# A graph-attention and mixture-of-experts kernel on one Trainium2 core: key groups in units 1 to 12, y on ScalarE, two more weight blocks turned on TensorE, twelve more first turns

## The chip, the cores and the metric

One core of one Trainium2 chip runs the whole program. The metric is the device time of one execution in microseconds; lower is better. The engines' names in the rows are PE (TensorE, with PEld for its weight loads), DVE (VectorE), ACT (ScalarE), POOL (GpSimd) and SP (SyncE, which only starts DMAs).

## What is computed

```python
x = x + gnn(layernorm(x))            # x is 384 x 1024
x = x + ffn(layernorm(x))
# gnn:
q = x @ wq.T + bq;  k = x @ wk.T + bk;  v = x @ wv.T + bv
q2 = q @ wiq.T + biq;  k2, v2 likewise       # 16 heads of 64
mask = full((384, 384), -inf); mask[src, dst] = softplus(w)[edge_type - 1]   # 6144 edges, the last one wins
out = softmax(q2 @ k2.T / 8 + mask) @ v2 @ wo.T + bo
# ffn: 8 experts of 704, the last four masked out, two chosen for each row
```

## The kernel before

Each product is made of three fp16 products: the weights and the activations are split into a high and a low half, and hi x hi, hi x lo and lo x hi are added. So each 128 x 1024 block of weights must be scaled, split and turned before TensorE can use it.

The change is in the first part, the outer stage, in which q, k and v are made. It has 24 units (4 rounds `it` of 6, `k` = 0 to 5); unit u = 6 it + k makes 128 rows of q, k or v from weight block u with 24 matmuls of 128 x 384 (L771). Two ways lead a block to TensorE:

- Through the DMA: ScalarE writes the high half from `raw` to `wn` (L1262, shown as `xn<-raw`, as `wn` lies in xn), VectorE the low half (L1600), and SP starts one DMA transpose of both (L455, shown as `w<-xn`), once the product of block u - 3 is done. Then SP reloads the slot of `raw` (L461).
- On TensorE: eight turns of fp32 pieces into banks 0 and 1 (L801), from which ScalarE and VectorE make the halves (L1250, L1588). `on_pe` says which blocks go so: every third (k % 3 == 2), and blocks 0 and 1 of the first round.

`w_ahead(it, k)`, called on ScalarE and VectorE at the head of unit u, splits the block of unit u + 3, and for k % 3 == 0 also that of unit u + 2 (turned). TensorE turns block u + 2 at the head of unit u (`turn_ahead`).

After a unit's product ScalarE writes the high half of the result (L1296, `y_part`). VectorE computes the same result in fp32 as y (L1651, its own `y_part`), and then the low half, y minus the high half (L1657). TensorE may write an accumulator again in unit u only when ScalarE and VectorE have read it in unit u - 2 (`y_hi`, `y_ready` in `outer_unit`).

Between the units the edges are brought into a mask. For each of 12 groups of 4 x 128 edges TensorE spreads the keys (`key_turns`, L783), VectorE finds edges that a later one replaces (`compare_keys`, L1667 to L1676), and GpSimd writes the values to two mask arrays in DRAM with four indirect DMAs (L671). `keys_per_unit` says how many groups stand behind each unit: before, one each in four of six units, through unit 17. When all are written, GpSimd reads both arrays back (L679); the attention joins them later (L1795). The arrays are filled first from `negmask`, which VectorE makes in `edge_values` (L1679 to L1698) along with the values. VectorE calls this ahead of its y of unit 0.

Behind the outer stage stands the inner stage (q2, k2, v2 with the attention, L771, L911), whose blocks 24 and up all go through the DMA, then wo, the gate and the experts. The first instructions on TensorE are `WARM_UP` = 24 turns of the identity with no use for their result (L790).

The order of the work is written out by hand: each engine has its own program, and semaphores tie them.

## Time and profile before

| | us |
|---|---|
| median of 3 runs | 520.75 |
| lowest and highest | 519.88, 526.56 |
| the profiled execution | 522.88 |
| its span | 521.1 |

The span is the time from the first to the last instruction of the profiled execution, and 1.8 us of that execution lie around it. Times in the rows count from the span's start. A matmul's end is modelled, and matmuls overlap, so the distance from the start of one to the start of the next is what it costs.

### The profile page before, as it was taken

To read this page: it belongs to the slowest core of one execution; us is meant where nothing else is said; L and a number is where in the kernel's file an instruction comes from. 1 tells how busy PE (TensorE), PEld (TensorE's weight loads), DVE (VectorE), ACT (ScalarE), POOL (GpSimd) and SP (SyncE) were. 2 spreads that over 40 slices of the span, in tenths; PEclk is the share of its full clock that TensorE was granted. 3 is DMA by queue.
4 is the path that set the end of the run, shared out by engine and by line. 5 is a ranking of instruction groups with operands and counts; after the bars stand their busy time and mean duration, and the time that the engine had idled before them with its cause. 6 is when DMAs were issued, how large, how long until landed. Compare 5 with 4: busy or idle time off the path is not lost.

```text
span 521.1 us, 12424 instructions
## 1 busy us (share of the span) xinstructions
PE 485.6 (93%) x4668; PEld 372.6 (71%) x4668; DVE 379.2 (73%) x834; ACT 268.9 (52%) x465; POOL 123.4 (24%) x147
## 2 busy tenths in 40 slices
PE   7889999996999999999988999969999999999986
PEld 6656666663767776777768999637888778888862
DVE  6598888863567777776777558987776766766777
ACT  3623333332587777777776313343554655555651
POOL 6057777750101010010042000311010010000550
PEclk8989999998999999999999999999999999999999
DMA  7689989999999787776887943296889699878833
GB/s 287 254 208 202 199 208 192 213 164 267 255 265 221 163 195 190 192 176 169 192 207 150 187 140 113 59 300 195 241 254 249 204 288 294 239 206 242 289 144 121
DMA packets 165363, 108.54 MB, mean 208 GB/s; under 512 B 108836, under 2 KB 150084, under 8 KB 165320
## 3 DMA queue, kind: packets, MB, share of 16 engines
q1 hardware_dynamic: 158560, 92.81, 71.1%
q0 software_dynamic: 5280, 11.70, 7.3%
q10 hardware_dynamic: 1480, 3.44, 1.9%
q8 instruction: 28, 0.46, 0.4%
q14 instruction: 15, 0.12, 0.1%
HBM read 75.14 MB, written 7.10 MB: 158 GB/s over the span
## 4 chain that ended last, share of the span: by engine, by line
PE 60%; DVE 16%; issue 10%; ACT 8%; DMA 4%; ACTq 1%; DVEq 1%; SPq 0%
PE bank L771 22%; PE bank L1141 13%; PE bank L1155 7%; PE bank L968 6%; DVE xn L1600 3%; DMA w<-xn 2%; PE bank L911 2%; PE bank L893 2%; ACT xn L1262 2%; PE bank L745 1%; DVE pt L1580 1%; ACT w L1404 1%; PE bank L801 1%; ACT y L1347 1%; PE bank L1203 1%
## 5 line engine op out<-in xcount | busy, mean ns | idle before, releaser
L771 PE MATMUL bank<-xt_hi,w 128*128 128x384 f16 (+1 forms) x416 | 98.8, 320 | 8.3 <-DMA w<-xn 4.4
L1141 PE MATMUL bank<-xn,w 128*128 128x224 f16 x800 | 95.3, 259 | 1.4 <-DVE kt_hi L2052 1.2
L1141 PEld LDWEIGHTS bank<-xn,w 128*128 128x128 f16 x800 | 76.6, 98 | 3.2 <-DVE kt_hi L2052 2.1
L1831 DVE SCALAR_TENSOR_TENSOR w<-raw,w 128x1024 f16<-128x1024 f32 x45 | 56.1, 1250 | 16.9 <-ACT w L1404 16.7
L771 PE MATMUL bank<-xt_lo,w 128*128 128x384 f16 (+1 forms) x208 | 65.5, 321 | 0.0
L1600 DVE SCALAR_TENSOR_TENSOR xn<-raw,xn 128x1024 f16<-128x1024 f32 x46 | 56.5, 1228 | 11.8 <-ACT xn L1262 11.6
L771 PEld LDWEIGHTS bank<-xt_hi,w 128*128 128x128 f16 x416 | 40.5, 100 | 33.3 <-DMA w<-xn 4.8
L671 POOL DMA_INDIRECT edge_mask<-val,place x48 | 57.0, 1188 | 21.2 <-issue 12.2
L1404 ACT ACTIVATE w<-raw 128x1024 f16<-128x1024 f32 x45 | 47.1, 1053 | 27.7 <-PE bank L1141 25.7
L1262 ACT ACTIVATE xn<-raw 128x1024 f16<-128x1024 f32 x46 | 48.4, 1052 | 4.2 <-DMA w<-xn 3.8
L1141 PE MATMUL bank<-negmask,w 128*128 128x224 f16 x160 | 41.5, 259 | 0.0
L1324 ACT ACTIVATE probs<-masked,negmax 128x384 f32<-128x384 f32 x48 | 29.5, 614 | 22.2 <-DVE negmax L1735 20.7
L911 PE MATMUL bank<-w,vt_hi 128*128 128x128 f16 x384 | 35.2, 219 | 0.0
L771 PE MATMUL bank<-kt_hi,w 128*128 128x384 f16 x128 | 34.8, 326 | 0.0
L771 PE MATMUL bank<-qt_hi,w 128*128 128x384 f16 x128 | 34.8, 326 | 0.0
L911 PE MATMUL bank<-w,vt_lo 128*128 128x128 f16 x192 | 33.6, 219 | 0.0
L714 POOL DMA_INDIRECT keyb<-normed_rows,tok x10 | 11.4, 1136 | 82.6 <-PE bank L1125 75.9
L911 PEld LDWEIGHTS bank<-w,vt_hi 128*128 128x128 f16 x384 | 29.7, 98 | 1.1
L1667 DVE SCALAR_TENSOR_TENSOR same<-bank,edge,later_than 128x512 f16<-128x512 f32 (+3 forms) x48 | 23.6, 548 | 7.9 <-PE bank L783 7.9
L1319 ACT ACTIVATE pt<-bank 128x384 f16<-128x384 f32 x48 | 23.1, 482 | 11.9 <-PE bank L745 11.7
L771 PEld LDWEIGHTS bank<-xt_lo,w 128*128 128x128 f16 x208 | 20.6, 99 | 11.7 <-issue 1.0
L1155 PE MATMUL bank<-w,vt_hi 128*128 128x512 f16 (+1 forms) x120 | 27.5, 379 | 0.3 <-DVE w L2064 0.3
(270 smaller groups left out, 1012.8 us busy)
## 6 DMA issues: line engine op xcount, KB each, us to landing
raw<-in_L_ffn_w SPq DMA_DIRECT2D x62, 512.0 KB, 4.7
raw<-in_L_gnn_wq SPq DMA_DIRECT2D x8, 512.0 KB, 4.5
raw<-in_L_gnn_wk SPq DMA_DIRECT2D x8, 512.0 KB, 3.9
raw<-in_L_gnn_wv SPq DMA_DIRECT2D x8, 512.0 KB, 4.2
raw<-in_L_gnn_wiq SPq DMA_DIRECT2D x8, 512.0 KB, 4.4
raw<-in_L_gnn_wik SPq DMA_DIRECT2D x8, 512.0 KB, 4.4
raw<-in_L_gnn_wiv SPq DMA_DIRECT2D x8, 512.0 KB, 4.5
raw<-in_L_gnn_wo SPq DMA_DIRECT2D x8, 512.0 KB, 4.4
```

What stands on the lines that cost most here:

```text
L671: pool.indirect_dma_start(mask_dram[c], bass.IndirectOffsetOnAxis(ap=place[:, b:b + 1], axis=0), val[:, b:b + 1], None).then_inc(mask_writ ...
L771: mm = pe.matmul(acc, w[wi][:, k, :], act[ai][:, k, :], start=(k == 0 and wi == 0 and ai == 0), stop=(k == KD - 1 and wi == 1))
L911: mm = pe.matmul(acc[:, cols], proj["v"][ai][:, k, cols], wb[2][wi][:, k, :], start=(k == 0 and ai == 0 and wi == 0), stop=(k == KD - 1 an ...
L968: mm = pe.matmul(dst, ot[ai][:, k, P * t:P * (t + 1)], wo_room[b][:, wi, k, :], start=(b % 4 == 0 and k == 0 and ai == 0 and wi == 0), sto ...
L1141: mm = pe.matmul(bank[which][:, 0:CAP], w[wi][:, k, :], xe[ai][:, k, :], start=(k == 0 and wi == 0 and ai == 0), stop=(k == KD - 1 and wi ...
L1155: mm = pe.matmul(out_bank[2 * st + half][0:rows_, :], ht[j % 2][hi_][:, P * st:P * st + rows_], w[wi][:, 512 * half:512 * (half + 1)], sta ...
L1262: act.activation(wn[k % 3][:, 0, :], raw[k][:], ACT.Copy, scale=W_SCALE).then_inc(w_hi, 1)
L1324: act.activation(probs[k % 3][:], masked[k % 2][:], ACT.Exp, scale=-1.0, bias=negmax[:, k:k + 1], accum_out=rowsum[:, k:k + 1]).then_inc(p ...
L1404: act.activation(wb[b][0][:].rearrange("p k c -> p (k c)"), raw[slot][:], ACT.Copy, scale=W_SCALE).then_inc(f_hi, 1)
L1600: dve.scalar_tensor_tensor(out=wn[k % 3][:, 1, :], in0=raw[k][:], scalar=W_SCALE, in1=wn[k % 3][:, 0, :], op0=ALU.mult, op1=ALU.subtract). ...
L1667: ins = dve.scalar_tensor_tensor(out=same16[:, at:at + width], in0=score_bank[n % 2][:, P * j:4 * P], scalar=edge[:, 3, b:b + 1], in1=late ...
L1831: dve.scalar_tensor_tensor(out=wb[b][1][:].rearrange("p k c -> p (k c)"), in0=raw[slot][:], scalar=W_SCALE, in1=wb[b][0][:].rearrange("p k ...
```

## The change

- `keys_per_unit`: one key group behind each of the units 1 to 12, in place of four in six units through unit 17.
- ScalarE makes y (the fp32 result) as well as the high half, right behind it; VectorE's `y_part` is gone. ScalarE waits for VectorE's low half of unit u - 2 before it writes y.
- `on_pe` takes two more blocks: block 4 (it 0, k 4) and block 22 (it 3, k 4), the fifth and the twenty-third. They are turned at the head of units 2 and 20, and SP starts no transpose for them.
- `edge_values` is cut in two: `edge_base` (the softplus values, the key offsets, the base of the mask) stands in unit 1, and the edges' values behind its low half. GpSimd waits for `values_ready` before the first indirect DMA. The copy of `edge[:, 2]` stands ahead of the work on blocks 1 and 2.
- `WARM_UP` is 36. Two loops in the device's program (ScalarE's over rounds 1 and 2, TensorE's over round 3 alone) are written out.

```diff
-            return outer and (k % 3 == 2 or (isinstance(it, int) and it == 0 and k < 2))
+            return outer and (k % 3 == 2 or (it == 0 and k < 2) or (it in (0, 3) and k == 4))
...
-        keys_per_unit = [[0, 1, 1, 0, 1, 1], [0, 1, 1, 0, 1, 1], [0, 1, 1, 0, 1, 1]]
+        keys_per_unit = [[0, 1, 1, 1, 1, 1], [1, 1, 1, 1, 1, 1], [1, 0, 0, 0, 0, 0]]
...
-        WARM_UP = 24
+        WARM_UP = 36
...
+            pool.wait_ge(values_ready, 1)
             for s in range(GROUPS // 2):
...
             def turn_ahead(it, k):
                 if k % 3 == 0:
                     weight_turns(it, k + 2)
+                elif on_pe(it, k + 2, True) and k == 2:
+                    weight_turns(it, k + 2)
...
-            with pe.Fori(KEY_ROUNDS, 4) as it:
+            for it in range(KEY_ROUNDS, 4):
...
-                    y_part(it, k, n, bias[:, n, ds(2 * it + i, 1)], proj["qkv"[n]][0][:, 2 * it + i, :],
-                           6 * it + (k + 1), W_BACK)
-            outer_round(0)
-            with act.Fori(1, 3) as it:
+                    b = bias[:, n, ds(2 * it + i, 1)]
+                    y_part(it, k, n, b, proj["qkv"[n]][0][:, 2 * it + i, :], 6 * it + (k + 1), W_BACK)
+                    if not (isinstance(it, int) and 6 * it + k < 2):
+                        act.wait_ge(y_split, 6 * it + (k - 1))
+                    act.activation(ybuf[k % 2][:], acc_bank[k % 2][:, 0:N], ACT.Identity, bias=b, scale=W_BACK
+                                   ).then_inc(y_ready, 1)
+            for it in range(4):
                 outer_round(it)
-            outer_round(3)
...
             dve.tensor_copy(edge[:, 3, :], acc_bank[1][:, 192:192 + NB]).then_inc(edge_step, 1)
+            dve.tensor_copy(edge[:, 2, :], acc_bank[1][:, 128:128 + NB]).then_inc(edge_step, 1)
             layer_norm_lo(0, 0, 2)
             w_turned_lo(0, 1)
             w_part(0, 2, True)
-            dve.tensor_copy(edge[:, 2, :], acc_bank[1][:, 128:128 + NB]).then_inc(edge_step, 1)
...
             def outer_unit(it, k):
                 n, i = k // 2, k % 2
-                y_part(it, k, bias[:, n, i:i + 1] if isinstance(it, int) and it == 0 else bias[:, n, ds(2 * it + i, 1)],
-                       ybuf[k % 2][:], W_BACK, 6 * it + (k + 1))
                 y_lo(6 * it + (k + 1), 6 * it + (k + 1), ybuf[k % 2][:], proj["qkv"[n]][0][:, 2 * it + i, :],
...
-                    if it == 0 and k == 0:
-                        edge_values()
+                    if it == 0 and k == 1:
+                        edge_base()
                     for _ in range(keys_per_unit[it][k]):
                         compare_keys(c)
                         c += 1
                     outer_unit(it, k)
+                    if it == 0 and k == 1:
+                        edge_values()
```

TensorE at the end of unit 1, before (L771 the product, L783 the keys, L801 the turns of a weight block):

```order
L771 MATMUL bank<-xt_hi,w 128x384
L783 MATMUL bank<-ends,ends_mul 128x128 x4
L771 MATMUL bank<-xt_hi,w 128x384 [waits y_ready,y_hi,w_lo]
L771 MATMUL bank<-xt_lo,w 128x384
L771 MATMUL bank<-xt_hi,w 128x384 x2
```

and now (the same at L776, L788 and L806):

```order
L776 MATMUL bank<-xt_hi,w 128x384
L788 MATMUL bank<-ends,ends_mul 128x128 x4
L806 MATMUL bank<-ident,raw 128x128 [waits w_lo,raw_in4]
L806 MATMUL bank<-ident,raw 128x128 x7
L776 MATMUL bank<-xt_hi,w 128x384 [waits y_ready,y_hi,w_lo]
```

Block 4's turns stand between the keys of group 0 and the product of unit 2.

ScalarE from the split of block 3 on, before (L1262 the high half of a block that the DMA turns, L1250 of one turned on TensorE, L1296 the high half of a result):

```order
L1262 ACTIVATE xn<-raw 128x1024 [waits raw_in3,bias_ready]
L1296 ACTIVATE qt_hi<-bank,bias 128x384 [waits mm_done]
L1262 ACTIVATE xn<-raw 128x1024 [waits raw_in4]
L1296 ACTIVATE qt_hi<-bank,bias 128x384 [waits mm_done]
L1296 ACTIVATE kt_hi<-bank,bias 128x384 [waits mm_done]
```

and now (L1269, L1257 and L1303 are the same lines, L1314 is y):

```order
L1269 ACTIVATE xn<-raw 128x1024 [waits raw_in3,bias_ready]
L1303 ACTIVATE qt_hi<-bank,bias 128x384 [waits mm_done]
L1314 ACTIVATE y<-bank,bias 128x384
L1257 ACTIVATE w<-bank 128x512 [waits w_turned,mm_done]
L1257 ACTIVATE w<-bank 128x512 [waits w_turned]
L1303 ACTIVATE qt_hi<-bank,bias 128x384 [waits mm_done]
L1314 ACTIVATE y<-bank,bias 128x384
```

y of units 0 and 1 is ScalarE's, and block 4 is taken from the banks.

VectorE from the split of block 3 to the first key comparison, before (L1681 to L1697 is `edge_values`, L1651 y, L1657 the low half of a result, L1667 the comparison):

```order
L1600 SCALAR_TENSOR_TENSOR xn<-raw3,xn 128x1024 [waits w_hi,mask_step]
L1681 SCALAR_TENSOR_TENSOR nsoft<-etw,sp_c 128x4 [waits soft_step]
...
L1697 SCALAR_TENSOR_TENSOR negmask<-ident,nsoft,off_diag 128x128 [waits fill_ready]
L1697 SCALAR_TENSOR_TENSOR negmask<-ident,nsoft,off_diag 128x128 x2
L1651 TENSOR_SCALAR y0<-bank2,bias 128x384 [waits y_hi]
L1657 TENSOR_TENSOR qt_lo<-y0,qt_hi 128x384 [waits y_hi,y_ready]
L1600 SCALAR_TENSOR_TENSOR xn<-raw4,xn 128x1024 [waits w_hi]
L1667 SCALAR_TENSOR_TENSOR same,later<-bank4,edge,later_than 128x512 [waits keys_turned]
```

and now (L1609, L1658, L1597, L1682 to L1691 and L1668 are the same in turn):

```order
L1609 SCALAR_TENSOR_TENSOR xn<-raw3,xn 128x1024 [waits w_hi,mask_step]
L1658 TENSOR_TENSOR qt_lo<-y0,qt_hi 128x384 [waits y_hi,y_ready]
L1597 SCALAR_TENSOR_TENSOR w1<-bank0,w1 128x512 [waits w_half]
L1597 SCALAR_TENSOR_TENSOR w1<-bank1,w1 128x512 [waits w_hi]
L1682 SCALAR_TENSOR_TENSOR nsoft<-etw,sp_c 128x4 [waits soft_step]
...
L1691 SCALAR_TENSOR_TENSOR negmask<-ident,nsoft,off_diag 128x128 [waits fill_ready,mask_step]
L1691 SCALAR_TENSOR_TENSOR negmask<-ident,nsoft,off_diag 128x128 x2
L1668 SCALAR_TENSOR_TENSOR same,later<-bank4,edge,later_than 128x512 [waits keys_turned]
```

The low half of unit 0 now stands ahead of all the edges' work, which follows block 4.

## Rows read from the trace of the kernel before

**Rows 1.** The page, part 1: busy us, share of the span, instructions.

```profile
PE 485.6 (93%) x4668; PEld 372.6 (71%) x4668; DVE 379.2 (73%) x834; ACT 268.9 (52%) x465; POOL 123.4 (24%) x147
```

**Rows 2.** Waits from 0 to 130 us: us in total, times, longest.

```profile
PE bank L771 <- DMA w<-xn: 4.4, 1, 4.4
...
POOL edge_mask L671 <- DVE place L1676: 5.4, 4, 1.4
```

**Rows 3.** Timeline of PE, units 1 to 3: start, length, instruction, idle before.

```profile
19.99 1.04 PE L801 MATMUL bank<-ident,raw 128*128 128x128 f32 x8
22.81 0.32 PE L771 MATMUL bank<-xt_hi,w 128*128 128x384 f16 x1 [1.78 <-DVE edge L1640]
...
26.71 0.39 PE L783 MATMUL bank<-ends,ends_mul 96*128 96x128 f16 x4
29.18 0.36 PE L771 MATMUL bank<-xt_hi,w 128*128 128x384 f16 x1 [2.09 <-DVE y L1651]
...
34.76 0.39 PE L783 MATMUL bank<-ends,ends_mul 96*128 96x128 f16 x4
34.98 1.04 PE L801 MATMUL bank<-ident,raw 128*128 128x128 f32 x8
35.87 0.33 PE L771 MATMUL bank<-xt_hi,w 128*128 128x384 f16 x1
```

**Rows 4.** Windows of 10 us: busy of each engine, then clock, DMA share, GB/s.

```profile
30.00:40.00 10.00, 10.00 (x60) 6.13 (x59) 9.26 (x28) 2.64 (x5) 6.31 (x13) 0.86 0.78 213
...
120.00:130.00 10.00, 7.91 (x41) 4.40 (x42) 3.00 (x4) 2.58 (x3) 0.00 (x0) 0.83 1.03 310
```

**Rows 5.** Timeline of PE around unit 22.

```profile
117.35 0.33 PE L771 MATMUL bank<-xt_hi,w 128*128 128x384 f16 x1
122.09 0.50 PE L771 MATMUL bank<-xt_hi,w 128*128 128x384 f16 x1 [4.42 <-DMA w<-xn]
...
127.21 0.49 PE L771 MATMUL bank<-xt_hi,w 128*128 128x384 f16 x2
```

**Rows 6.** Timeline of DVE, units 2 and 3.

```profile
35.19 0.75 DVE L1667 SCALAR_TENSOR_TENSOR same<-bank,edge,later_than 128x512 f16<-128x512 f32 x1 [0.53 <-PE bank L783]
...
37.47 0.61 DVE L1651 TENSOR_SCALAR y<-bank,bias 128x384 f32<-128x384 f32 x1
...
38.59 1.28 DVE L1588 SCALAR_TENSOR_TENSOR w<-bank,w 128x512 f16<-128x512 f32 x2
...
40.92 0.61 DVE L1651 TENSOR_SCALAR y<-bank,bias 128x384 f32<-128x384 f32 x1
```

**Rows 7.** Tile w on SP, the transpose of block 3: ns, start, and us to landing.

```profile
L455 SPq DMA_TRANSPOSE w<-xn x1: 1975/1975/1975, 25.9 to 25.9; - x1
DMA to landing us min/median/max: 4.7/4.7/4.7
```

**Rows 8.** The page, part 6: us to landing (median) of all transposes.

```profile
w<-xn SPq DMA_TRANSPOSE x39, 5.6
```

**Rows 9.** Tile w on SP, the transpose of block 22.

```profile
L455 SPq DMA_TRANSPOSE w<-xn x1: 4559/4559/4559, 110.2 to 110.2; - x1
DMA to landing us min/median/max: 11.8/11.8/11.8
```

**Rows 10.** Tile w on SP, the transpose of block 24.

```profile
L455 SPq DMA_TRANSPOSE w<-xn x1: 7986/7986/7986, 117.8 to 117.8; - x1
DMA to landing us min/median/max: 10.0/10.0/10.0
```

**Rows 11.** Timeline of POOL: both reads of the mask.

```profile
110.55 0.81 POOL L679 DMA_DIRECT2D negmask<-edge_mask  x1
115.32 0.78 POOL L679 DMA_DIRECT2D keyb<-edge_mask  x1 [3.96 <-DMA edge_mask<-val,place]
```

**Rows 12.** Timeline of PE, the first product of inner unit 24.

```profile
131.28 0.33 PE L771 MATMUL bank<-qt_hi,w 128*128 128x384 f16 x1
```

**Rows 13.** Window of 1 us at the start, columns as in rows 4.

```profile
9.00:10.00 1.00, 1.00 (x6) 0.65 (x5) 0.96 (x3) 0.67 (x2) 0.44 (x2) 0.50 0.61 169
```

45 lines of the change are left out of this document (22 added, 23 removed).

## The prediction

> **What bounds the kernel now.** I read the page's busy times first. The reader is to see one engine far ahead of the rest: TensorE is busy 93% of the span, VectorE 73%, ScalarE 52% [rows 1]. So an edit pays where TensorE waits, or where its clock has fallen, and the work of other engines costs only where TensorE comes to wait for it. Next the waits of the first 130 us: TensorE stood 4.4 us for the transpose of a weight block, and GpSimd 5.4 us in all for places of edges [rows 2]. Then TensorE's timeline, which shows three stalls in the outer stage. Ahead of unit 1 it waits for VectorE's copy of the edge types, ahead of unit 2 for VectorE's y of unit 0 [rows 3], and ahead of unit 22 for the DMA [rows 5]. Last the windows: the granted clock averages 0.86 in the window behind the second stall and 0.83 in the one with the third [rows 4]. The upper level is 2.4 GHz, the lower 1.2 GHz; TensorE had stood idle just before each fall.
>
> Four prices come from these rows. A unit's 24 matmuls cost 26.71 - 22.81 = 3.90 us, a key group 34.98 - 34.76 = 0.22, a turned block 35.87 - 34.98 = 0.89 [rows 3]. On VectorE a comparison with its places costs 37.47 - 35.19 = 2.28, y and the low half 38.59 - 37.47 = 1.12, and the low parts of two weight blocks 40.92 - 38.59 = 2.33, so 1.17 for one [rows 6].
>
> **The first stall.** The product of unit 1 waits for `edge_step` 2. Before, that copy stood behind the low halves of blocks 1 and 2; now it stands ahead of both. Block 2's turns begin at 19.99 and cost 0.89, so the product can start at 20.88 in place of 22.81 [rows 3]: 1.93 us. Nothing else is late, as block 1 is split before TensorE gets there.
>
> **The second stall.** Unit 2 waits for y of unit 0, which VectorE made only behind `edge_values`. Now ScalarE makes it in unit 0, behind the high half. Without the wait the product would follow the keys at 26.71 + 0.22 = 26.93, and it began at 29.18, so 2.25 us go. The stall also brought the clock down: that unit took 34.76 - 29.18 = 5.58 against 3.90 [rows 3], 1.68 more. Together 3.93.
>
> Next is late: block 3, whose transpose started at 25.9 and landed 4.7 later, at 30.6 [rows 7]. The new order starts unit 1 at 20.88, the keys at 24.78, block 4's turns at 25.00, unit 2 at 25.89, keys and block 5's turns by 30.90: block 3 is there 0.3 early. Block 4 could not come by the DMA in this order, since its split would follow that of block 3.
>
> **The third stall.** Block 22's transpose was issued at 110.2 and took 11.8 us to land [rows 9], beside the first read of the mask, issued at 110.55, and the second at 115.32 [rows 11]. Unit 22 would have begun at 117.35 + 0.16 = 117.51 and began at 122.09; it lasted to 127.37 (the second of the two matmuls that start at 127.21), 5.28 against 3.90 [rows 5]. So 4.58 + 1.38 = 5.96 us, and turning the block on TensorE takes it all away.
>
> **What is added on TensorE.** Two more turned blocks, 2 x 0.89 = 1.78, all on the path. The keys cost the same wherever they stand. Twelve more first turns fill the idle time ahead of the first activations. The clock was at its lower level in the turns that followed [rows 13], but ScalarE's work sets the pace there until 15.7. I count 0 and bound it by 0.5 either way: 0.3 us of turns too many, or a turn that ScalarE no longer waits for. Written-out loops: 0, as no gap stands at their ends.
>
> **What is added on VectorE and ScalarE.** Three units now hold three comparisons, three low halves and three split blocks on VectorE. Of the 1.12, y takes 0.61 [rows 6], leaving 0.51. So 3 x (2.28 + 0.51) + 3 x 1.17 = 11.9 us, against TensorE's 3 x 3.90 + 3 x 0.22 + 0.89 = 13.25. VectorE keeps up with 1.4 to spare; with y still on it, it would need 13.7. ScalarE was busy 2.64 of 10 us [rows 4] and takes over some 0.6 a unit, so it stays under half. Its new wait, for the low half of unit u - 2, queues behind it the splits of later blocks; by this working that low half is there 2.5 us or more early in every unit.
>
> The narrow place is the start. VectorE has block 4's low half at about 27.4, the base of the mask at 29.0, comparison and low half of unit 1 at 31.8, the values at 33.0, those of unit 2 at 35.8, and blocks 5 and 6 at 38.1. With the median landing of 5.6 [rows 8] block 6 is there at 43.7, and unit 6 wants it at 44.15; block 7 lands at about 48.3 with 48.27 wanted. I take 0.3 us of wait, from 0 to 1.5 (an estimate: twice the spread between 4.7 and 5.6, less the slack).
>
> **What block 24 does.** Its transpose went out at the end of unit 21, at 117.8, and took 10.0 us [rows 10]; unit 24 began at 131.28 [rows 12], so it was hidden behind the very stall that goes. Now it is issued at 117.8 - (1.93 + 3.93 - 0.89) + 0.89 + 0.3 = 114.0 and wanted at 131.28 - 10.04 + 0.3 = 121.5: 7.5 us. The mask's reads come earlier too. GpSimd starts some 0.5 later, as the base is later, and loses its 5.4 us of waits for places [rows 2], less four issue gaps of 0.3. So the reads go out 3.7 us earlier, at about 106.8 and 111.6, and the second again stands 2.4 us ahead of block 24. What is gone from the queues is block 22. Bounds: 0 with the median of 5.6, and 2.5 with 10.0, plus 1.4 if the clock falls. I take 0.4, nearer to the median.
>
> The trace has transposes of 4.7, 5.6, 10.0 and 11.8 us to landing [rows 7 to 10], so what else is in flight decides. The Trainium skill (Advanced Engine Details and Errata, X-Bar Transpose) says that transposes on this chip are as fast as regular DMAs; by that rule block 24 would never be late and the sum would be 0.4 higher. The long landings beside the mask's reads are why I don't count on it.
>
> **The sum.** 1.93 + 3.93 + 5.96 - 1.78 = 10.04, less 0.3 and 0.4, makes 9.3 us. The profiled execution of 522.88 becomes 513.6; it stands 2.1 above the median of the runs, 520.75, which becomes 511.5, or 1.8% less. Behind the outer stage all is as it was and moves forward with it. About 2% (10.4 us) is what a measurement can tell from no change.
>
> **Rivals.**
> - Block 24 is late. The second read and the loads are in flight as before, and block 24 again takes 10.0. Then 2.5 of wait and 1.4 of slow clock stand ahead of unit 24: a gain of 10.04 - 0.3 - 3.9 = 5.8, so 514.9. For it: the same 2.4 us between read and transpose. Against: one transpose fewer. Chance 0.18.
> - The third stall's time is given back. The DMA engines are at a share of 1.03 in that window [rows 4]; if they are what bounds the first inner units, these cannot move up, and only the start's gain and a little more remain: 1.93 + 3.93 - 1.78 + 0.7 = 4.8, so 516.0. Against it: the DMA moved 310 GB/s there while TensorE stood, a backlog that comes from two 11 us reads and soon ends. Chance 0.1.
> - All goes well and more. No wait at blocks 6, 7 and 24, and the first turns give 0.5: 10.5, so 510.2. Chance 0.12.
> - Slower than before: the queue's congestion passes on to inner blocks 24, 25 and 26, each landing after 11.8 as block 22 did. Block 24 lands at 125.8, 4.3 late, block 25, issued when SP is free again at about 122.5, 3.3 late, block 26 the same, and each stall brings 1.4 us of slow clock: 10.9 + 4.2 = 15.1 lost against 9.7 gained, so 526.2. It decides from the second late block on. Against it: the transposes behind block 24 found the reads landed, and they will again. Chance 0.03.
> - The change doesn't do what it says: VectorE falls behind and TensorE waits once in three units. It needs 1.4 us more per three units than worked out. Chance 0.03, gain 5, 515.8.
>
> **How the numbers follow.** The forecast has the remaining 0.54, with its own range of 509.8 to 513.5. Adding the first three rivals and half a microsecond of spread in the runs gives 508.8 to 516.5. Faster by over 2% means under 510.3: about half of the good rival and a quarter of the forecast, 0.2. Slower: 0.02. The rest, 0.78, is within 2%.
>
> **What would show it.** In the new profile TensorE has no idle time between 20.9 and unit 22 but for some tenths at units 3, 6 and 7, and the clock reads 1.00 from 13 to 130 us. Unit 1 starts at 20.9, unit 2 at 25.9, unit 6 at 44.2, unit 24 at about 121.9. The mask's reads start near 107 and 112. VectorE's low half of unit 1 stands near 31.8. A stall of over 1 us ahead of unit 24 says rival one; stalls every third unit say the last; unit 24 on time but the attention no earlier says the second.

## The result, and the profile after

| | before | after |
|---|---|---|
| median of 4 runs, us | 523.39 | 515.64 |
| lowest and highest | 519.88, 526.56 | 514.31, 517.5 |
| the profiled execution, its span | 522.88, 521.1 | 514.31, 512.6 |

The ratio is 0.9886, 95% interval 0.9837 to 0.9935: faster by 1.1%, which is within the 2% that counts as no change. The forecast was 511.5 us, 1.8% less. The time lies inside the range given, but 4.1 us above the forecast, and the forecast's own ratio, 0.9822, lies outside the interval. The profiled pair differs by 8.6 us, where the working said 9.3; the medians differ by 7.75, and the ratio, times 523.4, is 6.0. Of the 4.1 us above the forecast, 2.6 are the start that it was counted from (520.75 against 523.39) and 1.5 the gain (9.3 against 7.75). Much of what follows is about why these four numbers are not one. (The ratios and their intervals leave disturbed executions out; the medians don't.)

The page of the changed kernel, part 1 (answers to [rows 1]):

```profile
PE 486.4 (95%) x4696; PEld 374.6 (73%) x4696; DVE 364.9 (71%) x812; ACT 279.9 (55%) x491; POOL 117.8 (23%) x147
```

VectorE lost 14 us of work, ScalarE took 11. Waits of the changed kernel from 0 to 130 us, which answer to [rows 2]:

```profile
POOL edge_mask L675 <- DMA edge_mask<-negmask: 5.3, 1, 5.3
...
PE bank L776 <- DMA w<-xn: 1.5, 1, 1.5
...
POOL edge_mask L675 <- DVE place L1677: 0.3, 1, 0.3
```

One wait for a transpose is left on TensorE, and GpSimd's 5.4 us for places are 0.3. That is not a net gain: its wait for the fill of the mask arrays grew from 2.6 to 5.3 us. The page's line for the 48 writes, before and after (busy us, mean ns, idle us before them):

```profile
L671 POOL DMA_INDIRECT edge_mask<-val,place x48 | 57.0, 1188 | 21.2 <-issue 12.2
```

```profile
L675 POOL DMA_INDIRECT edge_mask<-val,place x48 | 50.7, 1055 | 21.2 <-issue 14.6
```

The idle time is the same 21.2 us; what got shorter, by 6.3 us, is the writes themselves. TensorE's timeline, units 1 to 4, 6, 7 and 24 (L806 the turns, L788 the keys, L776 the products), which answers to [rows 3, 5, 12]:

```profile
19.54 1.04 PE L806 MATMUL bank<-ident,raw 128*128 128x128 f32 x8
20.42 0.33 PE L776 MATMUL bank<-xt_hi,w 128*128 128x384 f16 x1
24.32 0.39 PE L788 MATMUL bank<-ends,ends_mul 96*128 96x128 f16 x4
24.55 1.04 PE L806 MATMUL bank<-ident,raw 128*128 128x128 f32 x8
25.43 0.33 PE L776 MATMUL bank<-xt_hi,w 128*128 128x384 f16 x1
...
30.43 0.33 PE L776 MATMUL bank<-xt_hi,w 128*128 128x384 f16 x1
...
34.55 0.33 PE L776 MATMUL bank<-xt_hi,w 128*128 128x384 f16 x1
...
43.69 0.33 PE L776 MATMUL bank<-xt_hi,w 128*128 128x384 f16 x1
47.59 0.39 PE L788 MATMUL bank<-ends,ends_mul 96*128 96x128 f16 x4
49.48 0.34 PE L776 MATMUL bank<-xt_hi,w 128*128 128x384 f16 x1 [1.50 <-DMA w<-xn]
...
122.41 0.33 PE L776 MATMUL bank<-qt_hi,w 128*128 128x384 f16 x1
```

Both stalls at the start are gone, and so is the one ahead of unit 22. What is new is the wait ahead of unit 7: without it the product would follow the keys at 47.59 + 0.22 = 47.81, so it cost 1.67 us. Windows of the changed kernel, columns as in [rows 4], and the window of [rows 13]:

```profile
9.00:10.00 1.00, 1.00 (x12) 1.00 (x10) 0.93 (x5) 0.95 (x2) 0.44 (x2) 1.00 0.59 156
...
30.00:40.00 10.00, 10.00 (x71) 6.36 (x70) 9.46 (x35) 5.54 (x10) 4.32 (x11) 1.00 0.68 215
...
120.00:130.00 10.00, 10.00 (x63) 6.04 (x62) 4.64 (x6) 5.33 (x8) 1.11 (x2) 1.00 1.06 230
```

The granted clock is 1.00 (the upper level, 2.4 GHz) in all three, where before it read 0.50, 0.86 and 0.83. Both reads of the mask on GpSimd, and the first one's time to landing (answers to [rows 11]). They landed in 7.1 and 5.8 us; before, in 11.3 and 10.7:

```profile
104.34 0.81 POOL L684 DMA_DIRECT2D negmask<-edge_mask  x1
108.72 0.79 POOL L684 DMA_DIRECT2D keyb<-edge_mask  x1 [3.56 <-DMA edge_mask<-val,place]
```

```profile
L684 POOL DMA_DIRECT2D negmask<-edge_mask x1: 812/812/812, 104.3 to 104.3; - x1
...
DMA to landing us min/median/max: 7.1/7.1/7.1
```

Last a place that nothing ahead of the prediction looked at. Behind the gate TensorE takes a branch, to a sparse or a dense way through the experts, and turns the chosen rows. The timeline of the kernel before, from the branch on ("issue" is idle time for which the profile shows no releaser):

```profile
347.08 0.98 PE L1125 MATMUL bank<-ident,keyb 128*128 128x128 f32 x8 [1.54 <-issue]
347.89 1.46 PE L1215 MATMUL bank<-negmask,vt_lo 128*128 128x512 f16 x6
351.84 1.47 PE L1215 MATMUL bank<-negmask,vt_lo 128*128 128x512 f16 x6 [2.49 <-issue]
```

and of the changed kernel:

```profile
338.83 1.50 PE L1132 MATMUL bank<-ident,keyb 128*128 128x128 f32 x8 [2.03 <-issue]
340.12 3.94 PE L1222 MATMUL bank<-negmask,vt_lo 128*128 128x512 f16 x12
```

The second idle stretch, 2.49 us behind 8 + 6 = 14 matmuls, is not there any more. No line of the change touches this place.

### The profile page after: what moved, and what is told of

It is laid out like the page before. It is cut to its first block, busy times and chain, and to the rows that moved or that the text cites. A ratio compares the mean times of both kernels' runs of the same rounds, so it can differ in the third digit from the quotient of the medians.

```text
span 512.6 us, 12448 instructions
## 1 busy us (share of the span) xinstructions
PE 486.4 (95%) x4696; PEld 374.6 (73%) x4696; DVE 364.9 (71%) x812; ACT 279.9 (55%) x491; POOL 117.8 (23%) x147
## 4 chain that ended last, share of the span: by engine, by line
PE 61%; DVE 17%; issue 11%; ACT 8%; DMA 2%; ACTq 1%; DVEq 1%
PE bank L776 22%; PE bank L1148 13%; PE bank L1162 7%; PE bank L975 6%; DVE xn L1609 3%; PE bank L918 2%; PE bank L900 2%; ACT xn L1269 2%; DMA w<-xn 1%; DVE pt L1589 1%; PE bank L750 1%; PE bank L806 1%; ACT w L1413 1%; DVE same L1668 1%; ACT y L1356 1%
## 5 line engine op out<-in xcount | busy, mean ns | idle before, releaser
L776 PE MATMUL bank<-xt_hi,w 128*128 128x384 f16 (+1 forms) x416 | 96.8, 314 | 1.5 <-DMA w<-xn 1.5
L776 PE MATMUL bank<-xt_lo,w 128*128 128x384 f16 (+1 forms) x208 | 64.1, 314 | 0.0
L1609 DVE SCALAR_TENSOR_TENSOR xn<-raw,xn 128x1024 f16<-128x1024 f32 x44 | 53.8, 1223 | 10.7 <-ACT xn L1269 10.1
L776 PEld LDWEIGHTS bank<-xt_hi,w 128*128 128x128 f16 x416 | 39.7, 98 | 24.4 <-DMA w<-xn 1.7
L675 POOL DMA_INDIRECT edge_mask<-val,place x48 | 50.7, 1055 | 21.2 <-issue 14.6
L1269 ACT ACTIVATE xn<-raw 128x1024 f16<-128x1024 f32 x44 | 46.5, 1056 | 1.3 <-DMA w<-xn 0.7
L776 PE MATMUL bank<-kt_hi,w 128*128 128x384 f16 x128 | 34.8, 326 | 0.0
L776 PE MATMUL bank<-qt_hi,w 128*128 128x384 f16 x128 | 34.8, 326 | 0.0
L719 POOL DMA_INDIRECT keyb<-normed_rows,tok x10 | 11.4, 1135 | 82.1 <-PE bank L1132 75.4
L1162 PE MATMUL bank<-qt_hi,vt_lo 128*128 128x512 f16 (+1 forms) x80 | 26.6, 396 | 2.4 <-DVE qt_lo L2069 2.4
L776 PEld LDWEIGHTS bank<-xt_lo,w 128*128 128x128 f16 x208 | 20.4, 98 | 10.9
```

The source lines that it names most:

```text
L675: pool.indirect_dma_start(mask_dram[c], bass.IndirectOffsetOnAxis(ap=place[:, b:b + 1], axis=0), val[:, b:b + 1], None).then_inc(mask_writ ...
L776: mm = pe.matmul(acc, w[wi][:, k, :], act[ai][:, k, :], start=(k == 0 and wi == 0 and ai == 0), stop=(k == KD - 1 and wi == 1))
L1162: mm = pe.matmul(out_bank[2 * st + half][0:rows_, :], ht[j % 2][hi_][:, P * st:P * st + rows_], w[wi][:, 512 * half:512 * (half + 1)], sta ...
L1269: act.activation(wn[k % 3][:, 0, :], raw[k][:], ACT.Copy, scale=W_SCALE).then_inc(w_hi, 1)
L1609: dve.scalar_tensor_tensor(out=wn[k % 3][:, 1, :], in0=raw[k][:], scalar=W_SCALE, in1=wn[k % 3][:, 0, :], op0=ALU.mult, op1=ALU.subtract). ...
```

## The experiments

Seventeen runs. Medians are of all executions of a kernel. The kernel before ran beside each on the same chip, with medians of 522.55 to 524.79 us; the ratios are against that. Where two runs made at different times are compared, the ratios are the safer figures, since each has its own kernel before; in us they are taken times 523.4.

### The changed kernel once more (1)

> The changed kernel once more, unaltered, in five rounds. My theory (the parts that the two traces show: 1.9 us at the first stall, 3.9 at the second, 6.0 at the third, 0.45 at the very start, less 1.8 for two turned blocks and 1.7 for a new stall at unit 7) expects 8.7 us less than the kernel before, a ratio of 0.983 to 0.984, and inner unit 24 at 122.6 us in the profile. The rival, that part of the gain at 122 us is given back behind it in most executions and the profiled one was a lucky one, expects a ratio of 0.988 to 0.990 and a span that is 2 to 3 us longer than 512.6 in the profile, with the difference behind unit 24.

516.19 us (515.57 to 518.31), ratio 0.989 [0.9853, 0.9926], and again a wait of 1.7 us ahead of unit 7. The result holds, and the ratio is the rival's and not the theory's: the parts read from one pair of traces add up to more than the executions show. The span is 1.6 us longer than in the first trace, 0.6 of it ahead of unit 24 (122.97) and 1.0 behind. The reference for the runs below is 516, ratio 0.989.

### One part undone at a time (2 to 7)

Block 22 through the DMA again:

```diff
-            return outer and (k % 3 == 2 or (it == 0 and k < 2) or (it in (0, 3) and k == 4))
+            return outer and (k % 3 == 2 or (it == 0 and k < 2) or (it == 0 and k == 4))
...
```

> The changed kernel with block 22 through the DMA again. The mask's reads now start at about 104.3 and 108.7, and block 22's transpose would start at about 104.5 to 105.5. My theory: it lands some 10 to 12 us later, beside the reads, while unit 22 wants it at about 113.1: a stall of 2 to 4 us and up to 1.4 us of slow clock, less 0.89 for the turned block that is not made: 1.5 to 4.5 us slower than the changed kernel. The rival, that the earlier end of the mask's writes alone had removed the third stall: no stall at unit 22, 0.9 us faster than the changed kernel.

521.05 us, ratio 0.9941 [0.9901, 0.998]: 5 us of the gain go, 2.7 by the ratios. Unit 22 waits 2.85 us and then runs at a clock of 0.66 (120 to 125 us). Not all that this trace loses is block 22's: unit 1 starts only at 22.78 in it, and unit 7 waits 2.88.

y on VectorE again:

```diff
...
-                    act.activation(ybuf[k % 2][:], acc_bank[k % 2][:, 0:N], ACT.Identity, bias=b, scale=W_BACK
-                                   ).then_inc(y_ready, 1)
...
+                dve.tensor_scalar(ybuf[k % 2][:], acc_bank[k % 2][:, 0:N], W_BACK, bias[:, n, 2 * it + i:2 * it + i + 1],
+                                  ALU.mult, ALU.add).then_inc(y_ready, 1)
```

> The changed kernel with y made on VectorE again (right behind ScalarE's high half, so unit 0's is still early). My theory: VectorE then needs 13.7 us for three units against TensorE's 13.25, and 0.6 us more ahead of block 7's split for each of units 0 to 3, so the stall at unit 7 grows from 1.7 to about 4 us and small stalls of 0.5 us per three units follow through unit 12: 3 to 5 us slower than the changed kernel. The rival, that moving y out of VectorE was worth only the second stall, which the move of the edges' work removes anyway: within 1 us of the changed kernel.

522.49 us, ratio 0.9989 [0.995, 1.0029]: nothing is left. TensorE's waits for y from 0 to 130 us in it:

```profile
PE bank L776 <- DVE y L1705: 4.1, 6, 1.4
```

Block 4 through the DMA again:

```diff
-            return outer and (k % 3 == 2 or (it == 0 and k < 2) or (it in (0, 3) and k == 4))
+            return outer and (k % 3 == 2 or (it == 0 and k < 2) or (it == 3 and k == 4))
...
```

> The changed kernel with block 4 turned by the DMA, as before the change. The prediction said that it could not come by the DMA in this order. Its split stands on VectorE behind block 3's, and unit 4 wants the block at 34.55 - 0.89 = 33.7. By the prediction it lands too late: split near 28, transpose landed 5 to 7 us later at 33 to 35, so up to 1.5 us of wait ahead of unit 4, against 0.89 saved, and the whole is 0.5 us slower to 0.9 us faster than the changed kernel. Rival (the turning of block 4 bought nothing): 0.9 us faster, no wait at unit 4, and block 7's wait unchanged or smaller, as SP and the splits are earlier.

523.04 us, ratio 0.999 [0.9945, 1.0034]. The expectation allowed 1.5 us of wait. TensorE ahead of unit 4, and SP's transpose of block 4:

```profile
39.69 0.50 PE L776 MATMUL bank<-xt_hi,w 128*128 128x384 f16 x1 [5.17 <-DMA w<-xn]
```

```profile
28.70 5.14 SPq L459 DMA_TRANSPOSE w<-xn  x1
```

From its start at 28.70 until TensorE went on at 39.69 it took 11 us, with GpSimd's fill of the mask arrays (issued at 29.17) in flight, and the clock stood at 0.50 from 40 to 45 us. A block that was thought barely late was 5.17 us late. The delay also made a second one: everything behind it is some 5 us later, so block 21's transpose, issued at 107.75, now stands beside the first read of the mask (106.88). Unit 21 waited 2.70 us for it, until 119.92, and the clock averaged 0.66 from 120 to 125 us. So the whole loss is not the price of block 4 at unit 4.

The copy of the edge types behind the low parts of blocks 1 and 2 again:

```diff
-            dve.tensor_copy(edge[:, 2, :], acc_bank[1][:, 128:128 + NB]).then_inc(edge_step, 1)
             layer_norm_lo(0, 0, 2)
             w_turned_lo(0, 1)
             w_part(0, 2, True)
+            dve.tensor_copy(edge[:, 2, :], acc_bank[1][:, 128:128 + NB]).then_inc(edge_step, 1)
```

> The changed kernel with the copy of the edge types back behind the low parts of blocks 1 and 2 on VectorE. Theory (the copy was worth the first stall, 1.93 us): the product of unit 1 starts near 22.3 to 22.8 in place of 20.4, every later unit 1.9 to 2.4 us later, and block 7 is then in time, so of that 1.5 to 1.7 comes back at unit 7: 0.3 to 2.4 us slower than the changed kernel. Rival (the clock falls as well, since TensorE stands 1.8 us ahead of unit 1): over 3 us slower.

520.39 us, ratio 0.9944 [0.9913, 0.9974]: 4.2 us slower than the changed kernel, 2.8 by the ratios. Unit 1 starts at 22.65, 1.9 to 2.2 later, as expected. But unit 7 isn't in time, it waits 2.54: VectorE's splits moved back by the same 2 us. Behind that wait the clock averages 0.83 from 50 to 60 us. The size is the rival's by the medians and between the two by the ratios; the fall of the clock stands behind another wait than the one that it named.

The old places of the keys:

```diff
-        keys_per_unit = [[0, 1, 1, 1, 1, 1], [1, 1, 1, 1, 1, 1], [1, 0, 0, 0, 0, 0]]
+        keys_per_unit = [[0, 1, 1, 0, 1, 1], [0, 1, 1, 0, 1, 1], [0, 1, 1, 0, 1, 1]]
```

> The changed kernel with the old places of the key groups (one behind four in six units, through unit 17). By the prediction the keys cost TensorE the same wherever they stand and their new places only bring the reads of the mask forward. Theory: the reads start at 108 to 113 in place of 104.3 and 108.7, block 24's transpose (issued at 114.8) is beside the second one and lands in 7 to 10 us, at 122 to 125, with 122.4 wanted: 0 to 4 us slower than the changed kernel (516.2 becomes 516.2 to 520). Rival (the earlier places load VectorE at the start and cost as much as they give): the same or faster, with unit 7 in time.

517.24 us, ratio 0.9888 [0.9853, 0.9922], the changed kernel's own. The reads start at 107.29 and 111.20, and no transpose beside or behind them is late; unit 7 still waits, 1.63 us. With block 22 on TensorE the new places are worth at most 1 us, and perhaps nothing.

24 first turns in place of 36 (`WARM_UP = 24`):

> The changed kernel with 24 first turns in place of 36. Theory A (the turns are worth what the profile shows): the turns of the first activations start no earlier, but the clock falls to 0.50 near 9 us again and the product of unit 1 comes 0.45 us later; 0.4 to 0.6 us slower than the changed kernel (516.2 becomes 516.7), the rest as there. Theory B (twelve instructions more or fewer decide something large later, as the two kernels with block 22 alone suggest, which differ by 4.9 us in their medians): 3 to 5 us slower, with idle stretches of TensorE for which the profile names no releaser.

516.48 us (513.58 to 518.13), ratio 0.9853 [0.9802, 0.9903]. The twelve turns are worth nothing that these runs can tell, as the prediction counted. The clock was 0.53 in the window at 9 us, where it is 1.00 in every trace with 36 or 40 turns. Unit 1 started at 21.93, but in the trace without block 22 on TensorE, with 36 turns, at 22.78: a start varies by more than the turns could give.

The first five parts cost 5.0, 6.5, 7.0, 4.4 and 1.2 us when undone one by one, by the ratios 2.7, 5.2, 5.2, 2.8 and 0, each uncertain by some 3. The sum, 24 or 16, is far more than the 7.75 or 6.0 that all of them bring together. The traces show why: undoing one part puts a wait back that the others have moved TensorE up to, or moves it up to another, as at units 7 and 21.

### Block 22 alone, and the second idle stretch (8 to 13)

The kernel before with block 22 turned on TensorE, and TensorE's loop over round 3 written out:

```diff
-            return outer and (k % 3 == 2 or (isinstance(it, int) and it == 0 and k < 2))
+            return outer and (k % 3 == 2 or (isinstance(it, int) and ((it == 0 and k < 2) or (it == 3 and k == 4))))
...
-            with pe.Fori(KEY_ROUNDS, 4) as it:
+            for it in range(KEY_ROUNDS, 4):
...
```

> The kernel before with block 22 alone turned on TensorE (and the loop over round 3 written out, which that needs). My theory: the third stall goes with the slow clock behind it, 5.96 us, for one turned block of 0.89: 5.1 us less than before, a ratio of 0.990, no stall ahead of unit 22 or 24, and the mask's two reads landing in about 7 us rather than 11.3 and 10.7, since one transpose fewer is beside them. The rival, that block 24 or the inner stage takes the time back: a stall of over 1 us ahead of unit 24 or 25, a gain of 1 to 3 us.

523.54 us, ratio 1.0005 [0.9976, 1.0034]. Unit 24 started 5.47 us earlier than in the first trace of the kernel before (1.9 earlier than in its second, below), and behind the gate the gain was gone:

```profile
343.66 0.89 PE L1130 MATMUL bank<-ident,keyb 128*128 128x128 f32 x7 [2.78 <-issue]
347.81 0.42 PE L1130 MATMUL bank<-ident,keyb 96*128 96x96 f32 x1 [3.26 <-issue]
```

The second stretch lies behind 7 matmuls here, and is longer. Was it the written-out loop? That alone (the two lines on `KEY_ROUNDS` above):

> The kernel before with TensorE's loop over round 3 of the outer stage written out, and nothing else. Theory (the 5 us that the run with block 22 alone lost behind the gate, 5.4 us in two idle stretches of TensorE ahead of L1130 against 1.5 to 2.5 in the others, come from where the program's instructions lie, which the written-out loop moves): the outer stage stays as before (unit 24 near 131.3), and behind the gate the two stretches show again, so some 3 to 5 us slower than before. Rival (that loss was block 22's own doing, or chance of that execution): within 1 us of before, idle ahead of L1130 at most 2.5 us.

522.78 us, ratio 0.9992 [0.9946, 1.0037]. The theory as written was wrong, the loop costs nothing; but the second stretch, 2.29 us, now lay behind 15 matmuls in place of 14. That is a place in the program, moved by one. With eight matmuls more for block 22's turns it is 15 - 8 = 7, as seen. So block 22 alone with `WARM_UP = 36`, twelve more again, should have none:

> Block 22 alone on TensorE, with 36 first turns in place of 24, so that every later instruction of TensorE lies twelve further on. Theory (the loss behind the gate hangs on where the instructions lie): the two idle stretches go or change size, and with them gone the gain of the outer stage stays, some 5 us faster than before (518 where before gives 523.4). The first turns alone are worth 0.4 to 0.5 us by the profile of the changed kernel. Rival (block 22 alone is worth nothing): as in the run with block 22 alone, 523.5, less 0.5.

518.62 us, ratio 0.9921 [0.9888, 0.9955], with one stretch of 2.59 us. Twelve turns that are worth nothing in the changed kernel gave 4.9 us here, 4.4 by the ratios. Next the kernel before with `WARM_UP = 36`, which should have it behind 14 - 12 = 2 (the expectation did not count this):

> The kernel before with 36 first turns in place of 24. The product of unit 1 waits for VectorE's copy of the edge types there, so by theory A (the turns are worth 0.45 us where the start of unit 1 hangs on ScalarE and TensorE) nothing or up to 0.5 us is gained: 523.4 becomes 522.9 to 523.4. Theory B (where the instructions lie decides): 2 to 5 us faster or slower, behind the outer stage.

528.82 us, ratio 1.0099 [1.0066, 1.0132], 5.2 us slower:

```profile
343.84 0.38 PE L1125 MATMUL bank<-ident,keyb 128*128 128x128 f32 x2 [1.91 <-issue]
349.07 1.28 PE L1125 MATMUL bank<-ident,keyb 128*128 128x128 f32 x6 [4.85 <-issue]
```

Behind 2 matmuls, as counted. And `WARM_UP = 40`, where it would lie 2 ahead of the branch:

> The kernel before with 40 first turns. Behind the gate TensorE stops a second time at a fixed place of its program: 14 matmuls behind the branch before, 15 with the loop written out, 7 with block 22's eight turns more, 2 with twelve first turns more. Theory (it is the place in the program): with sixteen more it would lie 2 matmuls ahead of the branch and isn't seen; idle ahead of L1125 is one stretch of about 2 us, none at L1215 or inside the turns, and the kernel is 2 to 3 us faster than before (521 against 523.4) and 6 to 8 us faster than with 36. Rival (more first turns cost time in themselves, or chance): no better than with 36, near 528.

521.94 us, ratio 0.9955 [0.9913, 0.9996], with one stretch of 3.04 us in its trace, which is of its slowest execution (527.73): 2.9 faster than before and 6.9 faster than with 36, as expected; by the ratios 2.4 and 7.5. Last the changed kernel with `WARM_UP = 18`:

> The changed kernel with 18 first turns in place of 36. Theory (the second idle stretch lies at a fixed place of the program): it shows 5 matmuls behind the branch, inside the eight turns of L1132, with 3 to 5 us of idle time and a fall of the clock behind it; 3 to 6 us slower than the changed kernel (516.2 becomes 519 to 522), with the outer stage at most 1 us later. Rival (24 first turns gave the same time as 36, so 18 will too): within 1 us of the changed kernel, one idle stretch of about 2 us.

520.71 us (519.08 to 522.49), ratio 0.9955 [0.9924, 0.9986], 4.5 us slower than the changed kernel (3.4 by the ratios), though unit 24 started earlier than in any other trace, at 121.68:

```profile
341.35 0.98 PE L1132 MATMUL bank<-ident,keyb 128*128 128x128 f32 x4 [2.94 <-issue]
345.68 1.01 PE L1132 MATMUL bank<-ident,keyb 128*128 128x128 f32 x4 [3.35 <-issue]
346.48 4.92 PE L1222 MATMUL bank<-negmask,vt_lo 128*128 128x512 f16 x12
```

Four matmuls behind the branch. Five were expected from 15 - 10, with the loop written out as in the two kernels above; 14 - 10 would be four. The change also adds a few other instructions ahead of the branch, which the count of matmuls leaves out.

| kernel | matmuls added ahead of the branch | second stretch behind | its idle time, us | from the branch to the end, us |
|---|---|---|---|---|
| before, three traces | 0 | 14 | 2.49, 3.69, 2.39 | 174.0, 176.8, 173.9 |
| loop written out | 0 | 15 | 2.29 | 175.9 |
| block 22 alone | 8 | 7 | 3.26 | 177.3 |
| changed, 18 first turns | 10 | 4 | 3.35 | 177.9 |
| before, 36 first turns | 12 | 2 | 4.85 | 179.2 |
| before, 40; changed, 24 | 16 | none | - | 173.9, 173.6 |
| block 22 alone, 36; changed without block 4 or 22 | 20 | none | - | 173.8, 172.3, 172.4 |
| changed | 28 | none | - | 172.2 to 173.8 |

The last column is the span less the start of the first matmul behind the branch; the last row has seven traces: the changed kernel twice, both unit 7 runs, the old keys, the late copy and y on VectorE. In the traces of the kernel before, its repetition and the one with the loop written out the mean is 175.6 us, in the changed kernel's two, the unit 7 runs and the one with old keys 173.1: the second stretch and the slow clock that can follow it cost some 2.5 us.

The page of the kernel before lists what this is, in part 3 (queue, packets, MB, share), and its DMA view has one such packet in the window from 349.0 to 349.5. It starts at 349.35, 2.5 us ahead of TensorE's return at 351.84:

```profile
q8 instruction: 28, 0.46, 0.4%
```

```profile
q8 instruction: 1, 0.02, 13.8%
```

In the trace with 36 first turns the packet starts at 346.70 and TensorE returns at 349.07, 2.4 us later; in three more (before again, block 22 alone, 18 first turns) the same distance is 2.4 to 2.5 us. The first stretch has such a packet too, 2.9 us ahead of TensorE's return in each of six traces (344.16 to 347.08 before, 335.95 to 338.83 in the changed kernel). In the changed kernel the second packet starts at 342.5, while TensorE works, and nothing waits. A packet holds 0.46 MB / 28 = 16 KB. All this fits a wait for the next piece of TensorE's program. That the packets belong to TensorE's program is a reading of these times; no run shows it directly.

### The third stall (14, 15)

The kernel before again, for its trace:

> The kernel before, once more, for its trace. If its third stall and the slow clock behind it are always there, unit 24 starts near 131.3 and the trace shows 4 to 5 us of wait for block 22's transpose. If they are a matter of how the reads of the mask fall, as the run with TensorE's loop written out (2.0 us, unit 24 at 126.98) suggests, it starts between 125 and 131 and part of the forecast gain was never there in a common execution. Behind the gate the second idle stretch stands again behind 14 matmuls (8 turns and 6 of L1215), since the program is the same.

523.3 us. TensorE ahead of unit 22:

```profile
119.94 0.34 PE L771 MATMUL bank<-xt_hi,w 128*128 128x384 f16 x1 [2.42 <-DMA w<-xn]
```

2.42 us in place of 4.42, no fall of the clock behind it, unit 24 at 127.75 in place of 131.28. The size of that stall is a matter of the execution.

The kernel before, with the reads of the mask held back:

```diff
+            pool.wait_ge(mm_done, 22)
             for c, dst in enumerate((negmask[:], over)):
```

> The kernel before, but GpSimd waits until unit 21's product is done before it reads the mask arrays back (near 117.5 in place of 110.55 and 115.32). Theory (the reads in flight make block 22's transpose late): the transpose issued near 110 lands in 4.5 to 6.5 us, the wait of up to 4.4 us ahead of unit 22 goes, and block 24's transpose, issued beside the reads now, lands in 10 us or more; unit 24 wants it near 126 and waits 1 to 3 us. In all 1 to 4 us faster than before. Rival (block 22's landing is slow by itself, from the loads and GpSimd's writes): the wait of 2 to 4.4 us at unit 22 stays.

529.74 us, ratio 1.0078 [1.003, 1.0126], slower, against the expectation. What the reads do to a transpose is as expected. Block 22's transpose, and both reads:

```profile
L455 SPq DMA_TRANSPOSE w<-xn x1: 3860/3860/3860, 110.2 to 110.2; - x1
...
DMA to landing us min/median/max: 5.8/5.8/5.8
```

```profile
negmask<-edge_mask POOLq DMA_DIRECT2D x1, 576.0 KB, 9.6
keyb<-edge_mask POOLq DMA_DIRECT2D x1, 576.0 KB, 11.2
```

Issued at the same 110.2 as in [rows 9], it landed in 5.8 us in place of 11.8, and unit 22 didn't wait. The price moved to block 24, issued at 117.39 beside the reads. SP's queue on blocks 24 and 25, and TensorE on unit 24:

```profile
117.39 2.97 SPq L455 DMA_TRANSPOSE w<-xn  x1
121.29 8.85 SPq L455 DMA_TRANSPOSE w<-xn  x1
```

```profile
128.82 0.50 PE L772 MATMUL bank<-qt_hi,w 128*128 128x384 f16 x1 [3.71 <-DMA w<-xn]
```

It landed after 11.4 us, TensorE waited 3.71, and the clock averaged 0.57 from 130 to 135 us. So a transpose beside the reads is late, and holding the reads back only changes which one. Of the prediction's rival "slower than before" this shows the first late block; units 25 and 26 didn't wait. The trace does not show where the median's loss comes from: it is of one of the faster executions (524.98), and unit 24 starts earlier in it than in the first trace of the kernel before.

### Unit 7 (16, 17)

Two tries to have block 7 in time, each with one key group moved to behind unit 13: that behind unit 4 in the first, behind unit 3 in the second. (The expectations count some of these units from one.)

```diff
-        keys_per_unit = [[0, 1, 1, 1, 1, 1], [1, 1, 1, 1, 1, 1], [1, 0, 0, 0, 0, 0]]
+        keys_per_unit = [[0, 1, 1, 1, 0, 1], [1, 1, 1, 1, 1, 1], [1, 1, 0, 0, 0, 0]]
...
+        keys_per_unit = [[0, 1, 1, 0, 1, 1], [1, 1, 1, 1, 1, 1], [1, 1, 0, 0, 0, 0]]
```

> The changed kernel with the key group of unit 5 moved behind unit 14, so that VectorE splits block 7 some 2.3 us earlier. Theory (unit 7 waits 1.5 to 1.7 us because block 7's low half leaves VectorE only at 42.1 and the transpose takes 7.3 us to land): the split ends near 39.9, it lands before unit 7 wants it at 47.8, and the stall goes: 1.2 to 1.7 us faster than the changed kernel, 514.5 where that gives 516.0. Rival (the landing time grows with the later blocks' queue, or block 8's turns or a later block wait in its place): within 0.5 us of the changed kernel, with the wait at another unit. The last key group comes two units later, so the mask's reads start up to 5 us later; if that reaches block 24 the gain is lost again.

515.27 us, ratio 0.9893 [0.9817, 0.9969], no change, with 1.71 us of wait. The edit missed: unit 4's group stands behind block 7's split on VectorE, not ahead of it.

> The changed kernel with the key group behind unit 3 moved behind unit 14. VectorE compares that group between the splits of block 6 and of block 7, so block 7's split ends 2.3 us earlier, near 39.8, and its transpose can start then. Theory (unit 7's wait is the late split plus a landing of 7.3 us): it lands near 47.1 to 48 and the wait of 1.5 to 1.7 us goes: 1.2 to 1.7 us faster than the changed kernel. Rival (the landing stretches because the reloads of raw and the mask's writes are in flight, wherever it starts; or block 6's own landing delays it): at most 0.5 us faster.

517.18 us, ratio 0.99 [0.9845, 0.9954], and a wait of 1.62. The split did end earlier, at 38.90 + 1.22 = 40.12. SP's queue, blocks 6 and 7:

```profile
38.54 3.07 SPq L459 DMA_TRANSPOSE w<-xn  x1
41.65 0.58 SPq L465 DMA_DIRECT2D raw<-in_L_gnn_wq  x1
42.33 3.64 SPq L459 DMA_TRANSPOSE w<-xn  x1
```

SP was busy with block 6's transpose and the load behind it until 42.23, so block 7's started as late as ever, and TensorE could go on 7.7 us later, at 50.06. The rival was right: behind VectorE stands the queue.

None of these versions beats the changed kernel by more than its own spread.

## Why the prediction was right or wrong

By its own steps, against the profiled pair:

- **The first stall, 1.93.** Right, and 0.46 more: unit 1 at 20.42, where 20.88 was forecast. The turns ahead of it came 0.45 earlier (19.54 in place of 19.99), in a trace with no slow clock at 9 us. Undone, unit 1 was 1.9 to 2.2 later again.
- **The second stall, 3.93.** Right: from unit 1 to unit 2 it takes 25.43 - 20.42 = 5.01 us, as worked out (25.89 - 20.88), and the clock stays up.
- **Block 4 could not come by the DMA.** Right, and understated: it was 5.17 us late.
- **The cost on TensorE, 1.78.** Right: a turned block takes 25.43 - 24.55 = 0.88.
- **VectorE and ScalarE.** Right: the low half of unit 1 began at 31.34 and ended near 31.8, as forecast, and TensorE's products never wait for either engine from unit 1 to unit 24. The rival "VectorE falls behind" is what came with y left on VectorE.
- **Blocks 6 and 7, 0.3 us.** Wrong by 1.4: block 6 was in time, block 7 cost 1.67. The working took the median landing of 5.6 us [rows 8]; from issue to TensorE's start it took 49.48 - 42.15 = 7.3, beside GpSimd's first indirect writes and the reloads. That is outside the bound of 1.5 that was given.
- **Block 24, 0.4 us, and the reads 3.7 us earlier.** Block 24 was in time, so the 0.4 was not lost. The reads came 6.2 and 6.6 us earlier, but not by the steps that were given: GpSimd's first write started 2.87 us later (37.83 in place of 34.96) where 0.5 was counted, its idle time among the writes stayed at 21.2 us, and the writes took 6.3 us less. They landed in 7.1 and 5.8; why so soon isn't shown. Rivals one and two fall: the attention moved up with unit 24, by the same 8.87.
- **The landing times.** The Trainium skill (Advanced Engine Details and Errata, X-Bar Transpose) has transposes as fast as regular DMAs. The rows don't speak against it. Of the 512 KB loads issued from 108 to 130 us in the kernel before, one took 10.2 us beside the same reads, where the median of its kind is 4.5:

```profile
raw<-in_L_gnn_wiv SPq DMA_DIRECT2D x1, 512.0 KB, 10.2
```

```profile
raw<-in_L_gnn_wiv SPq DMA_DIRECT2D x8, 512.0 KB, 4.5
```

  What the prediction drew from it, that block 24 would then never be late, was drawn too far: a transpose and a load can be late together.
- **Unit 24**, the sum of these: 8.87 us earlier, where 9.3 was forecast.
- **The inner stage, the gate and the experts, 0.** The total says 8.57 us, so only 0.3 were lost, but by terms that cancel. The second idle stretch's 2.49 went; a first stretch longer by 0.49 and a slow clock behind it (0.75 from 340 to 345 us) gave back some 2.0, and a slow clock near the end cost 1.33, of which 0.6 came back before the span's end.

So against the execution that it was made from, the sum was good to 0.7 us. The failed step is another: "the profiled execution of 522.88 becomes 513.6; it stands 2.1 above the median of the runs". It carried the terms of one execution over to the median, as if each stall were of that size always. The traces of the kernel before, and of the same order with other first turns, say otherwise (us; the last column is the wait ahead of unit 22):

| trace | unit 1 | unit 24 | between | wait |
|---|---|---|---|---|
| before | 22.81 | 131.28 | 108.47 | 4.42 |
| before again | 22.66 | 127.75 | 105.09 | 2.42 |
| loop written out | 22.30 | 126.98 | 104.68 | 2.02 |
| 36 first turns | 22.69 | 124.17 | 101.48 | 0.47 |
| 40 first turns | 24.48 | 131.88 | 107.40 | 3.05 |
| changed | 20.42 | 122.41 | 101.99 | - |
| changed again | 20.75 | 122.97 | 102.22 | - |

The mean of the first five is 105.4 us (104.9 without the one with 40 first turns, whose execution took 527.73); four more traces of the changed kernel with other keys or 24 first turns lie between 102.3 and 102.7. A common execution of the kernel before so loses 105.4 - 102.3 = 3.1 us against the changed one between unit 1 and unit 24, not 6.5, and 2.0 at unit 1: some 5 us in the outer stage, where 9.3 was forecast. The term that was mis-sized is the third stall, 5.96: its wait averages (4.42 + 2.42 + 2.02 + 0.47 + 3.05) / 5 = 2.5, and the clock falls behind it in two of the five, for 1.38 and 1.68 us, so on average it costs some 3 us.

A second step failed the other way: "behind the outer stage all is as it was and moves forward with it". The second idle stretch is gone, some 2.5 us by the traces, because the change happens to add 28 matmuls ahead of the branch. Some 5 and 2.5 make the 7.5 that the medians show (7.75 and 7.17). That the gain missed the forecast by only 1.5 us is so in part luck: a term that nobody had in mind gave back more than half of what the outer stage fell short by. The split is an estimate from single traces. By the ratios, which give 5.8 to 6.0 us for the whole, the kernel before with the stretch taken away by 40 first turns is 2.4 us faster than before, which leaves 3.4 to 3.6 for all the rest of the change; and the changed kernel with the stretch put back (18 first turns, and nearer to the branch) is 2.4 us faster than before.

The three runs that the forecast started from also had a median 2.6 us below what 29 more gave (523.36).

## What to carry to other kernels

A stall that waits for a DMA, and the slow clock behind it, varied here from 0.47 to 4.42 us of wait at one place: before such a stall goes into a sum, look at it in two or three traces, and forecast its mean. Adding or removing instructions ahead of a branch moved a second idle stretch here, worth from nothing to 7.5 us for 4 to 18 idle turns more or less; when a small edit gains or loses a few us at a place that it doesn't touch, look for idle time without a releaser there, and count instructions. Undoing parts one at a time shows which ones are needed, but not what each is worth: here the pieces add up to some three times the whole.

## What was not expected of the hardware

- **Idle stretches behind a branch.** After the branch behind the gate TensorE stands 1.5 to 3.0 us in every trace. It may stand a second time, 2.3 to 4.9 us, at a fixed place of its program, which moved matmul by matmul as instructions were added ahead of it (14, 15, 7, 4 and 2 behind the branch). The longest was the nearest to the branch, 4.85 behind 2; the three behind 14 spread from 2.39 to 3.69 by themselves. A 16 KB packet of the queue that the profile calls "instruction" starts 2.9 us ahead of the end of the first stretch and 2.4 to 2.5 us ahead of the end of the second.
- **The same idle time, another clock.** The same stall brings the clock down in one execution and not in the next. TensorE stood 2.08 or 2.09 us ahead of unit 2 in all eight traces without the changed order; behind it the clock fell (0.66 to 0.72 from 30 to 35 us) in five and stayed at 1.00 in three. The kernel before with 36 first turns and the kernel before again, windows from 30 to 35 us:

```profile
30.00:35.00 5.00, 5.00 (x38) 3.40 (x36) 4.90 (x14) 1.70 (x4) 2.15 (x9) 1.00 1.05 297
```

```profile
30.00:35.00 5.00, 5.00 (x26) 2.70 (x24) 4.42 (x13) 0.18 (x1) 2.14 (x9) 0.66 0.98 284
```

  So too near the end: after 2.37 us of idle time at 498.88 the changed kernel ran at 0.71, and with a key group moved (the first of the two unit 7 runs), after 2.37 us at 500.25, at 1.00:

```profile
500.00:505.00 5.00, 5.00 (x18) 2.20 (x17) 4.03 (x7) 2.21 (x4) 0.00 (x0) 0.71 0.00 0
```

```profile
500.00:505.00 5.00, 4.53 (x21) 2.09 (x22) 4.59 (x7) 2.37 (x4) 0.00 (x0) 1.00 0.00 0
```

  From that wait to the span's end it takes 13.7 us in the first and 13.0 in the second. So it is a part of why executions of one kernel differ. What decides it stays open.
- **Transposes beside a large transfer through GpSimd's queue.** They took 10.0 to 12 us beside the two reads of the mask (576 KB each), 11 beside the fill of the mask arrays, 7.3 to 7.7 beside the indirect writes, and 5.8 for the same block with the reads held back. A plain load beside the reads took 10.2. Which of them meets the transfer can be moved, by moving the transfer or, as block 21 in the run without block 4, by being late oneself.
